# A conditional mixture-of-experts layer whose front goes by four sets of 1024 tokens, with features on the partitions

## The diff under test

A token now lies on each partition: a chunk is 128 consecutive tokens, which is four whole instances. The 32 chunks go in four sets of eight, and each set is normalised, routed and sent alone. TensorE multiplies each chunk of Z with a 128x128 matrix that subtracts the mean over the 32 tokens of an instance; the product comes out with features on the partitions and tokens along the free dimension. There ScalarE squares it, VectorE sums the squares of each instance, and h is two passes (a scale and a shift for each feature and instance). So h is made already transposed for the router, and TensorE turns it back to rows for the table. Gamma and beta are computed with features on the partitions too; the embedding rows are chosen by a product with a 0/1 matrix in place of an indirect load. The places of a set come from three accumulating products (tokens on earlier partitions, tokens in earlier chunks, the base of the region). There is one list of the first 38 tiles, behind the fourth set, where there were two; all 32 chunks are sent before the first tile is handed on, where it was 26. A table row grows by one word. The expert loop is the same.

The diff, cut to its core (new lines; the removed ones stand in the kernel above):

```diff
+++ after
+S, SE, SH, S2 = 32, 64, 128, 64
 P = 128
 FC = FF // P
+CHUNKS = B * T // P
+CB = P // T
+QUAD = 4
+QUADS = CHUNKS // QUAD
+SETS = 4
+SET = CHUNKS // SETS
+SQ = SET // QUAD
+SB = SET * CB
+QB = QUAD * CB
+KET = 2 * E * SET
+G_A, GO_A, TOKEN = 2 * D, 2 * D + 2, 2 * D + 4
+G_B, GO_B = G_A + 1, GO_A + 1
+ROW = 2 * D + 5
...
+            for s in range(SETS):
+                c = slice(s * SET, (s + 1) * SET)
+                sp.dma_start(X[:, c, :], x_rows[:, c, :]).then_inc(x_in[s], 16)
+                if s == 0:
...
+                if s == 1:
+                    sp.dma_start(w_router[:, :], router_w).then_inc(norm_in, 16)
+                    sp.dma_start(g_col[:, :], column(ln_g)).then_inc(norm_in, 16)
+                    sp.dma_start(b_col[:, :], column(ln_b)).then_inc(norm_in, 16)
...
+            sp.wait_ge(tiles_ready, 1)
+            for p in range(SETS):
+                for q in range(p * SQ, (p + 1) * SQ):
+                    sp.wait_ge(sent[q], 16 * QUAD)
+                if p == SETS - 1:
                     sp.wait_ge(filled, 16 * (CE + 1))
                 for i in range(TILES_BY[p - 1] if p else 0, TILES_BY[p]):
                     load(i)
...
+            pool.memset(center[:, :], -1.0 / T)
+            of_block = center[:, :].rearrange("p (j t) -> p j t", t=T)
+            settle(pool.affine_select(out=of_block, in_=of_block, compare_op=ALU.is_ge, fill=0.0,
+                                      base=0, pattern=[[-T, CB], [0, T]], channel_multiplier=1))
+            settle(pool.affine_select(out=of_block, in_=of_block, compare_op=ALU.is_ge, fill=0.0,
+                                      base=T - 1, pattern=[[T, CB], [0, T]], channel_multiplier=-1))
+            pool.wait_ge(ident_ready, 1)
+            pool.tensor_tensor(center[:, :], center[:, :], ident[:, :], ALU.add).then_inc(center_ready, 1)
...
+            def send(c):
+                if c % QUAD == 0:
+                    pool.wait_ge(row_sb, c // QUAD + 1)
+                if c % SET == 0:
+                    pool.wait_ge(place_ready, c // SET + 1)
+                    pool.wait_ge(gate_ready, c // SET + 1)
+                pool.indirect_dma_start(out=rows[:, :], out_offset=bass.IndirectOffsetOnAxis(ap=H[:, c, GO_A:GO_A + 1].bitcast(i32), axis=0),
+                                        in_=H[:, c, :], in_offset=None).then_inc(sent[c // QUAD], 16)
...
+            def squares(s):
+                for q in range(s * SQ, (s + 1) * SQ):
+                    act.wait_ge(zc_ps, q + 1)
+                    if q >= 2:
+                        act.wait_ge(sq_summed, q - 1)
+                    act.activation(sq[:, q % 2, :], pZc[q % 4], ACT.Square).then_inc(sq_ready, 1)
+            def instance_sd(s):
+                b = slice(s * SB, (s + 1) * SB)
+                act.wait_ge(vt_ready, s + 1)
+                act.activation(inst[:, 2, b], inst[:, 1, b], ACT.Sqrt).then_inc(sdt_ready, 1)
+            def rows_out(s):
+                for q in range(s * SQ, (s + 1) * SQ):
+                    act.wait_ge(row_ps, q + 1)
+                    act.activation(H[:, QUAD * q:QUAD * q + QUAD, 0:D], pRow[q % 2].rearrange("p (c d) -> p c d", d=D), ACT.Copy).then_inc(row_sb, 1)
...
+            squares(0)
+            layer_sd(1)
+            instance_sd(0)
+            layer_norm(1)
+            rows_out(0)
             act.wait_ge(b1_ps, 1)
             act.activation(B1[:, :], pB1, ACT.Copy).then_inc(b1_sb, 1)
+            for s in range(SETS):
+                exponentials(s)
+                if s + 1 < SETS:
+                    squares(s + 1)
+                    if s + 2 < SETS:
+                        layer_sd(s + 2)
+                    instance_sd(s + 1)
+                    if s + 2 < SETS:
+                        layer_norm(s + 2)
+                    rows_out(s + 1)
...
+            def instance_sums(s):
+                for q in range(s * SQ, (s + 1) * SQ):
+                    b = slice(q * QB, (q + 1) * QB)
+                    dve.wait_ge(sq_ready, q + 1)
+                    V.tensor_reduce(inst[:, SUM, b], sq[:, q % 2, :].rearrange("p (b t) -> p b t", t=T), AX.X, ALU.add).then_inc(sq_summed, 1)
+                b = slice(s * SB, (s + 1) * SB)
+                dve.wait_ge(sq_summed, (s + 1) * SQ)
+                V.tensor_scalar(inst[:, VT, b], inst[:, SUM, b], g2_col[:, 0:1], EPS_IN, ALU.mult, ALU.add).then_inc(vt_ready, 1)
+            def make_h(s):
+                b = slice(s * SB, (s + 1) * SB)
+                dve.wait_ge(sdt_ready, s + 1)
+                settle(V.reciprocal(inst[:, RT, b], inst[:, SDT, b]))
+                V.tensor_tensor(inst[:, CO_A, b], GG[:, b], inst[:, RT, b], ALU.mult)
+                settle(V.tensor_tensor(inst[:, CO_C, b], gshift[:, b], inst[:, RT, b], ALU.mult))
+                settle(V.tensor_tensor(inst[:, CO_C, b], inst[:, CO_C, b], beta[:, b], ALU.add))
+                token = lambda q: hT_all[:, q * QUAD * P:(q + 1) * QUAD * P].rearrange("p (b t) -> p b t", t=T)
+                of_b = lambda a, q: over_t(inst[:, a, q * QB:(q + 1) * QB], QB)
+                for q in range(s * SQ, (s + 1) * SQ):
+                    V.tensor_tensor(token(q), pZc[q % 4].rearrange("p (b t) -> p b t", t=T), of_b(CO_A, q), ALU.mult).then_inc(scaled, 1)
+                for q in range(s * SQ, (s + 1) * SQ):
+                    dve.wait_ge(scaled, q + 1)
+                    V.tensor_tensor(token(q), token(q), of_b(CO_C, q), ALU.add).then_inc(hT_ready, 1)
...
+            def route(s):
+                c = slice(s * SET, (s + 1) * SET)
...
+                logit = te(pLogit[s])
+                dve.wait_ge(logit_ps, s + 1)
+                settle(V.tensor_reduce(rs[:, M1, :], logit, AX.X, ALU.max))
...
+                settle(V.tensor_tensor(ket(mine[:, s, :]), tie_set, chosen_set, ALU.is_equal))
+                V.tensor_tensor_scan(scan[:, s, :], again[:, :], mine[:, s, :], 0.0, ALU.mult, ALU.add).then_inc(runs_ready, 1)
+                settle(V.tensor_tensor(lg[:, 1, c], rs[:, M2, :], rs[:, SW, :], ALU.mult))
+                V.tensor_tensor(lg[:, 0, c], rs[:, M2, :], lg[:, 1, c], ALU.subtract).then_inc(d_ready, 1)
+                dve.wait_ge(count_ps, s + 1)
+                settle(V.tensor_tensor(where[:, :], mine[:, s, :], pPos[s], ALU.mult))
+                V.tensor_reduce(H[:, c, GO_A:GO_A + 2].bitcast(i32), where[:, :].rearrange("p (k e t) -> p t k e", k=CLASSES, e=E), AX.X, ALU.max).then_inc(place_ready, 1)
+                V.tensor_tensor(come[:, :, s + 1, :], come[:, :, s, :], pTot[s].rearrange("p (k e) -> p k e", e=E), ALU.add).then_inc(come_ready, 1)
+                dve.wait_ge(exp_ready, s + 1)
+                settle(V.tensor_tensor(rs[:, SUM_E, :], eg[:, 0, c], eg[:, 1, c], ALU.add))
+                settle(V.reciprocal(rs[:, RSUM, :], rs[:, SUM_E, :]))
+                V.tensor_tensor(H[:, c, G_A:G_A + 2], eg[:, :, c].rearrange("p k t -> p t k"),
+                                rs[:, RSUM, :].rearrange("p (t a) -> p t a", a=1).to_broadcast([P, SET, CLASSES]), ALU.mult).then_inc(gate_ready, 1)
+                if s + 1 < SETS:
+                    V.tensor_tensor(base[:, s + 1, :].rearrange("p (k e) -> p k e", e=E), first[0:1, :, 0, :], come[0:1, :, s + 1, :], ALU.add).then_inc(come_ready, 1)
...
+            dve.wait_ge(ids_in, 32)
+            settle(V.tensor_copy(ids_f[:, :], ids_b[:, :]))
+            dve.wait_ge(subject_ready, 1)
+            V.tensor_scalar(chosen[:, :], ids_f[:, :], subject[:, 0:1], None, ALU.is_equal).then_inc(chosen_ready, 1)
+            dve.wait_ge(seT_ps, 1)
+            V.tensor_copy(seT[:, :], pSeT).then_inc(seT_sb, 1)
+            layer_stats(0)
+            layer_rsd(0)
+            dve.wait_ge(rsd_ready, 1)
+            for c in range(SET):
+                last = V.tensor_scalar(Z[:, c, :], X[:, c, :], st[:, MEAN, c:c + 1], st[:, RSD, c:c + 1], ALU.subtract, ALU.mult)
+                if c % QUAD == QUAD - 1:
+                    last.then_inc(z_dve, 1)
...
+            instance_sums(0)
+            layer_rsd(1)
+            make_h(0)
+            layer_stats(2)
             dve.wait_ge(consts, 1)
+            V.tensor_copy(base[:, 0, :].rearrange("p (k e) -> p k e", e=E), first[0:1, :, 0, :]).then_inc(come_ready, 1)
+            for s in range(SETS):
+                route(s)
+                if s + 1 < SETS:
+                    instance_sums(s + 1)
+                    if s + 2 < SETS:
+                        layer_rsd(s + 2)
+                    make_h(s + 1)
+                    if s + 3 < SETS:
+                        layer_stats(s + 3)
+            list_first()
             tiles_out(0)
...
+            def centers(s):
+                for q in range(s * SQ, (s + 1) * SQ):
+                    if s == 0:
+                        pe.wait_ge(z_dve, q + 1)
+                    else:
+                        pe.wait_ge(z_act, q + 1 - SQ)
+                    if q >= 4:
+                        pe.wait_ge(scaled, q - 3)
```

(181 more changed lines are left out.)

453 lines of the change are left out of this document (126 added, 327 removed).

## The program it belongs to

```python
mu = x.mean(-1, keepdims=True); var = x.var(-1, keepdims=True)      # x: (B, T, D) = (128, 32, 128)
h = (x - mu) * rsqrt(var + 1e-05) * ln_g + ln_b
m_t = h.mean(1, keepdims=True); v_t = h.var(1, keepdims=True)       # over the 32 steps of an instance
h_norm = (h - m_t) * rsqrt(v_t + 1e-08)
se = subj_emb[subject_ids]
hyp = relu(se @ hyp_w1 + hyp_b1) @ hyp_w2 + hyp_b2
sty = relu(hyp @ sty_w1 + sty_b1) @ sty_w2 + sty_b2
gamma, beta = split(sty, 2); gamma = softplus(gamma) + 1e-08
h = h_norm * gamma[:, None, :] + beta[:, None, :]
probs = softmax(h.reshape(-1, D) @ router_w)                        # 8 experts
gates, idx = top_k(probs, 2); gates = gates / gates.sum(-1)
combine[token, idx] = gates
hid = relu(h_flat @ exp_w1[e] + exp_b1[e])                          # FF = 512
y = sum over e of combine * (hid @ exp_w2[e] + exp_b2[e])
out = x + y
```

## The kernel as it stood

| | before |
|---|---|
| median of 3 runs | 270.44 us (270.29 to 270.71) |
| profiled execution, its own time | 270.42 us |
| span of its profile | 268.6 us |
| mean granted TensorE clock | 0.831 |
| TensorE busy | 192.6 us (72%) |
| VectorE busy | 157.7 us (59%) |
| GpSimd busy | 121.8 us (45%) |
| ScalarE busy | 113.1 us (42%) |

### Its profile

How to read it: one execution, slowest core, us unless ns; L and a number is a source line. 1 busy time by engine, 2 the same in 40 slices (tenths; PEclk the granted TensorE clock), 3 DMA queues, 4 the chain that set the end, 5 groups by cost and what they waited for, 6 DMA issues and landing times.

```text
span 268.6 us, 6464 instructions
## 1 busy us (share of the span) xinstructions
PE 192.6 (72%) x1440; PEld 178.7 (67%) x1440; DVE 157.7 (59%) x548; ACT 113.1 (42%) x355; POOL 121.8 (45%) x146
## 2 busy tenths in 40 slices
PE   0192904869213159999999999609999999999910
PEld 0040304769212159899999999609999999999910
DVE  1998999972786015766666565404666666656410
ACT  1088801222000115456565656304565656565600
POOL 6100019307307776777554545510454545454540
PEclk9998685555555558999999999957999999999985
DMA  6899600002112266666665530124554343301000
GB/s 185 189 327 306 185 0 0 0 2 90 70 40 82 99 202 215 220 200 200 189 182 153 164 130 27 48 59 121 135 147 131 106 103 109 97 32 36 32 6 0
DMA packets 26214, 31.02 MB, mean 115 GB/s; under 512 B 4484, under 2 KB 21416, under 8 KB 26179
## 3 DMA queue, kind: packets, MB, share of 16 engines
q1 hardware_dynamic: 20978, 19.76, 27.4%
q0 software_dynamic: 4608, 10.66, 11.2%
q10 hardware_dynamic: 592, 0.20, 0.3%
HBM read 17.32 MB, written 14.47 MB: 118 GB/s over the span
## 4 chain that ended last, share of the span: by engine, by line
PE 58%; DVE 21%; DMA 7%; issue 3%; POOL 3%; ACT 2%; SPq 1%; DVEq 0%; POOLq 0%; ACTq 0%
PE ps L853 25%; PE ps L867 24%; PE ps L845 3%; PE ps L796 3%; POOL rows L335 3%; DMA se<-in_L_cond_subj_emb_dram,idx 2%; DVE H L562 2%; DVE H L563 2%; DVE Q L532 2%; DMA tile_in<-rows 2%; PE ps L790 1%; ACT Z L387 1%; DVE stats L488 1%; DVE co L526 1%; DVE co L545 1%
## 5 line engine op out<-in xcount | busy, mean ns | idle before, releaser
L458 ACT ACTIVATE hid<-ps,B 128x128 f32<-128x128 f32 x304 | 87.6, 368 | 91.2 <-PE ps L853 91.1
L853 PE MATMUL ps<-hT,w_tile 128*128 128x128 f32 x608 | 84.9, 285 | 2.2 <-DVE hT L734 2.2
L867 PE MATMUL ps<-W,hid 128*128 x608 | 81.4, 277 | 0.5 <-ACT hid L458 0.5
L853 PEld LDWEIGHTS ps<-hT,w_tile 128*128 128x128 f32 x608 | 77.7, 200 | 3.4 <-issue 1.6
L867 PEld LDWEIGHTS ps<-W,hid 128*128 128x128 f32 x608 | 75.0, 194 | 0.8 <-issue 0.8
L353 POOL DMA_INDIRECT out_dram<-tile_in x38 | 37.3, 982 | 46.0 <-DVE tile_in L723 45.7
L718 DVE TENSOR_TENSOR y<-ps,B 128x128 f32<-128x128 f32 x76 | 22.2, 292 | 47.3 <-PE ps L867 47.3
L345 POOL DMA_INDIRECT rows<-tile_in x38 | 38.0, 1000 | 26.2 <-DVE tile_in L723 23.4
L335 POOL DMA_INDIRECT rows<-H,place x32 | 31.3, 979 | 31.2 <-DVEq L636 22.1
L711 DVE COPY w_tile<-W 128x512 f32 x76 | 32.8, 432 | 15.5 <-issue 8.5
L845 PE MATMUL ps<-ident,tile_in 128*128 128x128 f32 x76 | 21.7, 288 | 16.8 <-DMA tile_in<-rows 16.3
(11 more groups left out here) (171 smaller groups left out, 124.2 us busy)
## 6 DMA issues: line engine op xcount, KB each, us to landing
tile_in<-rows SPq DMA_DIRECT2D x76, 130.0 KB, 2.4
H<-in_x_dram SPq DMA_DIRECT2D x4, 512.0 KB, 7.1
W<-in_L_cond_exp_w_dram SPq DMA_DIRECT2D x1, 2048.0 KB, 9.7
rows<-filling SPq DMA_DIRECT2D x14, 130.0 KB
rows<-filling SPq DMA_DIRECT2D x1, 780.0 KB
rows<-tile_in POOLq DMA_INDIRECT x38, 2.8
out_dram<-tile_in POOLq DMA_INDIRECT x38, 2.4
B<-in_L_cond_exp_b_dram SPq DMA_DIRECT2D x1, 512.0 KB, 10.4
```

Source lines behind the costliest of these rows:

```text
L458: last = act.activation(hid[:, i % 2, c, :], pHid[i % 2][:, c // 2, c % 2, :], ACT.Relu, bias=B1[:, bass.ds(b[i] + c, 1)])
L853: last = mm(pHid[i % 2][:, c // 2, c % 2, :], w1_tile[:, i % 4, c * P:(c + 1) * P], hT[:, i % 2, :], start=True, stop=True)
L867: last = mm(pY[i % 2], hid[:, i % 2, c, :], W2[:, bass.ds(w + c * D, D)], start=(c == 0), stop=(c == FC - 1))
```

## Expected

The expert loop of 76 tiles sets the end, its start bound by a serial, mostly VectorE chain. Start 91.6 to 79 us saves 12.6: 270.4 to 257.8, plus 0.7 for queueing; 258.5 us, 252.5 to 265.5 in 8 of 10.

## On the chip

Faster: a run takes 0.77% less time than it did.

The changed kernel takes 268.55 us (median of 20 runs, 267.25 to 270.43), against 270.73 us of the kernel before measured beside it (20 runs, 269.94 to 271.83). The ratio is 0.9923, with a 95% interval of 0.9901 to 0.9945: a small gain of 0.8%, where 4.4% was forecast (258.5 of 270.44 us). The time lies above the stated range. A ratio is formed from the fast runs alone, so it can differ a little from the quotient of the two medians.

The account below looks back on a forecast made before the run.

Parts of the forecast that it names:

- a start of the loop at 79 us: Expert loop: starts near 79 us after the change, against an old front worth a loop start at 91.6 us; 12.6 us less.
- the logits of the first set at 24 us: Front: the first set's logits come near 24 us, after x, style chain, table loads and first h.
- three periods of 14.6 us: Front, per set: square sums 1.5, reciprocals and coefficients 1.5, four passes 2.6, logits 2, routing about 7.0; about 14.6 us.
- 11 us for routing that set and listing the tiles: Behind the fourth set's logits: routing 7 us, so routed at 75 us, then listing the tiles 3.5 to 4 us.
- the logits behind the last pass of h: TensorE in each set: logits of eight chunks put at 2 us, from 1.7 us for four at half clock.
- The list behind the last set: Between the fourth set's routing and the expert loop: listing the tiles takes 3.5 to 4 us as before.
- The lead of the old loop: Old expert loop: two tiles behind it at 96.3 us, the other 74 at 2.33 us each; worth a start at 91.6 us.
- rival: Front: exposed handovers make every set over 19 us, loop start 93 us, time 272 us; slower overall was given 0.05.
- two examples: Rival's exposed handovers in every set: counts behind centring on TensorE, and table loads between Exp and Sqrt.

## Afterwards

### Why the prediction was wrong in size

The prediction had the direction, and the place where the change acts (the start of the expert loop). It forecast 258.5 us and a start of the loop at 79 us; measured are 268.55 us and a start at 92.3 us. It had added up three parts: the logits of the first set at 24 us, three periods of 14.6 us to the fourth set, and 11 us for routing that set and listing the tiles. The fourth set's logits were so put at 67.8 us and were read at 75.8; routing took 7.6 us and not 7; from its end to the loop it took 8.9 us and not 4. The step that failed first is the period, which priced TensorE's work between VectorE's passes too low:

- **The half clock of TensorE in the front, the main cause.** The period of a set was put at 14.6 us, with 2 us for the logits behind the last pass of h, and nothing for a wait for the counts beyond what the old routing had. Measured was a mean period of 15.85 us. The logits took 3.56 us, and in the last two sets VectorE waited 3.1 us for them; in the first two it waited 2.2 and 2.4 us for the counts behind them. TensorE rests about 6 us while VectorE makes h, and the logits then run at a granted clock of 0.50. The forecast had read 1.7 us for half as many logits at half clock and counted 2 us for all of them, as if the first half hid beneath VectorE's last pass; only 0.45 us did. With products that nobody reads in TensorE's idle stretches, and nothing else changed, the kernel took 260.38 us (0.955 of before, against 0.9923). With such products only up to the last set it took 261.34 us (0.9628): the logits of the first two sets fell to 1.92 us, the period to 14.0 us, and the fourth set's logits were read at 69.2 us. That is 6.6 of the 8.0 us by which they had come late. That these times come close to the forecast 258.5 us is in part luck, since with the products the loop still began at 85.7 us and not at 79.
- **The list behind the last set.** From the end of routing to the unbroken loop 4 us were put, the cost of the list itself; the load behind it was put at nothing. It was 8.9 us (83.4 to 92.3): 3.8 us for the list, and 5.1 us for SyncE's issue and a landing of 2.87 us, because the single list lets no load go out ahead of it. In the old kernel the loads did not wait for the list: it was out at 84.5 us, and the load that held the loop went out at 93.7 us, behind the sends. With the tiles of the first three sets listed while VectorE waited for the last logits, the kernel took 264.81 us (0.9743), 1.8% less.
- **The first set.** Its logits were put at 24 us and were read at 28.3. Some 1.0 us of this is the half clock, counted above: with the added products they were read at 27.2. The largest wait of VectorE ahead of them is 3.0 us in the chain ahead of h, where ScalarE's first square root comes behind the style network's activations and a table load (the sums are ready at 10.0 us, the root ends at 12.9). That order was read from the trace and not tried.
- **The lead of the old loop.** The old front was credited with two tiles done before the stall, 4.7 us. They were only begun: both transposed, and the first of two products done for one of them. From the start of the unbroken loop to the first finished tile it took 8.0 us before (96.25 to 104.2) and 8.1 after (92.3 to 100.4), and to the end of the span 172.3 and 173.0 us. So the lead was worth at most 0.7 us. A part of it may have been given back to the clock, which was 0.50 and 0.64 in the 8 us from 96 us on before, and 0.50 and 0.85 in those from 92 us on after; that was not tried. This error ran the other way and hid a part of the rest.

The prediction had named a rival: handovers between engines exposed in every set, over 19 us a set, a loop start at 93 us and 272 us in all. Handovers to TensorE were exposed in every set, but a set took 15.9 us. That the loop began at 92.3 us, close to the rival's 93, is luck: the rest came from the first set and the late load. Of its two examples, the counts did wait for centring on TensorE, some 1.1 and 1.2 us in the first two sets and 0.1 us in the third. With the transposes moved from ahead of the counts to behind them the kernel took 0.9861 of before (0.9804 to 0.9918), which is not clear of the change alone; in the trace ScalarE's copies then delayed its square root. Table loads, the other example, stood beside the chain and not in it in the second to fourth set.

The old kernel hid a part of this price. With such products in its idle stretches it took 1.0039 of before (0.9997 to 1.0081), though its first tile was finished 3.1 us earlier (101.1 against 104.2 us): the loop then waited for a load that went out at 111.75 us, behind SyncE's stores of filler rows. The change moved the front from passes of VectorE and GpSimd to short bursts of TensorE with a wait of VectorE behind each, and it is these waits that the half clock makes longer. What the full clock would be worth in the old front's own logits stays open, since the products did not bring it there.

The page TensorE: Matmul & The Clock Gate of the Trainium skill says in its part 1 that "the default state is throttled, and activity releases the throttle". The trace agrees where TensorE rests (0.50 at 36 to 40 us of the changed kernel, with no product) and where the added products fill its rests (1.00 at 36 to 40 us). The sentence alone does not tell what the kernel before shows from 56 to 68 us: 12.0 us busy of 12.0, at 0.50 throughout.

### What to carry to other kernels

When a stage is cut into short rounds that pass between engines, price each of TensorE's bursts at the clock that its own rests leave it: the granted clock by stretch shows it, and a filling with unread products shows in one run what the clock costs, provided the trace then shows the full clock where it matters and the products stand ahead of nothing that is waited for. A kernel that does not gain from the filling may have another wait behind it, as the old one had. Where a list or an address opens a loop, its price is counted to the landing of the first loads, and a part of it that is known early is worth issuing early, best in a wait that is there anyway. The lead of a pipelined loop is not the tiles begun times the time of a tile: here two begun tiles were worth at most 0.7 us.

### What the runs showed of the hardware

- In the kernel before, TensorE was busy all the time from 56 to 68 us, with logits (128x128 weights, eight moving columns) and transposes by turns, and the granted clock stayed at 0.50:

```profile
56.00:60.00 4.00, 4.00 (x20) 4.00 (x21) 2.77 (x17) 1.30 (x3) 0.00 (x0) 0.50 0.02 4
60.00:64.00 4.00, 4.00 (x22) 4.00 (x21) 1.65 (x12) 1.19 (x2) 2.96 (x3) 0.50 0.18 67
64.00:68.00 4.00, 4.00 (x23) 3.84 (x23) 0.28 (x3) 0.60 (x1) 2.90 (x4) 0.50 0.28 100
```

- With products added ahead of and behind that stretch, the clock was 1.00 at 48 to 52 us and fell to 0.50 while TensorE rested (0.24 us busy from 52 to 56 us). It stayed there through the logits and transposes. The added products begin at 68.7 us:

```profile
64.00:68.00 4.00, 4.00 (x23) 3.84 (x22) 0.28 (x3) 0.60 (x1) 2.88 (x3) 0.50 0.28 100
68.00:72.00 4.00, 4.00 (x21) 4.00 (x21) 2.78 (x8) 0.00 (x0) 1.92 (x2) 0.54 0.29 102
72.00:76.00 4.00, 4.00 (x39) 4.00 (x37) 3.41 (x13) 0.24 (x1) 0.00 (x0) 1.00 0.26 71
```

- In the changed kernel with products up to the last set, the logits of the second set (38.6 to 40.6 us) run at the full clock. It falls within the next stretch, in which TensorE is busy all the time with the end of the logits, transposes and centring, and comes back in the one after:

```profile
36.00:40.00 4.00, 3.30 (x31) 3.14 (x29) 3.90 (x14) 2.89 (x8) 3.08 (x3) 1.00 0.28 100
40.00:44.00 4.00, 4.00 (x26) 4.00 (x26) 3.59 (x21) 2.48 (x3) 2.88 (x3) 0.63 0.30 104
44.00:48.00 4.00, 3.61 (x26) 3.17 (x26) 2.48 (x15) 2.45 (x4) 0.96 (x1) 0.94 0.20 69
```

- The logits of eight chunks (16 products in the trace) take 3.56 us at a granted clock of 0.50 and 1.92 us at 1.00.
